# Windowed attention with normed q and k: probabilities normalised ahead of their turns, output formed feature-major

### What does this kernel compute?

```python
def _L0_ffn_ref(x, wqkv, q_scale, k_scale, wo, ...):      # DIM 128, 8 heads of 64, WINDOW 64
    def local_attention(q, k, v):
        b, h, n, d = q.shape
        w = n // WINDOW
        bq = q.reshape(b, h, w, WINDOW, d) * QK_SCALE
        ...
        bk, bv = (look_around(bk), look_around(bv))       # the block before, and its own: 128 keys
        sim = jnp.einsum('bhwid,bhwjd->bhwij', bq, bk)
        mask = (i < j) | (i > j + WINDOW) | (j == -1)
        sim = jnp.where(mask, -jnp.finfo(sim.dtype).max, sim)
        attn = jax.nn.softmax(sim, axis=-1)
        out = jnp.einsum('bhwij,bhwjd->bhwid', attn, bv)
        return out.reshape(b, h, n, d)

    def _layer(x, ...):
        h = shift_token(x)
        q, k, v = jnp.split(h @ wqkv, 3, axis=-1)
        ...
        q = l2norm(q) * qs
        k = l2norm(k) * ksc
        q, k = rotary_xpos(q, k)
        o = local_attention(q, k, v)
        x = x + o.transpose(0, 2, 1, 3).reshape(b, n, INNER) @ wo
        ...                                               # then a gated feed-forward part
        return x
    for l in range(2):
        x = _layer(x, ...)
    return x

x = L0_attn_x                                             # 4 x 1024 x 128
x = x + 0.5 * _L0_ffn_ref(_layernorm(x), ...)
x = x + _L0_attn_ref(_layernorm(x), ...)                  # another attention, of 16 heads, window 32
x = x + 0.5 * _L0_ffn_ref(_layernorm(x), ...)
...                                                       # mixture, linear attention, mixture
```

### What was edited?

ScalarE's exponentials also write the sum of each row (`accum_out`) to `rec2`. VectorE takes the reciprocals of these sums and multiplies the probabilities with them in SBUF, once for each half of the heads, before TensorE turns them. The products with the values exchange their operands: the values are the stationary operand, without their column of ones, the turned probabilities move, and the result lies feature-major in the bank that the second turn of probabilities used. So the turn of the output, the reciprocals and the normalisation from PSUM behind the values are gone, and ScalarE copies `oT` straight from the products. In VectorE's order the normalisations stand behind the rotary product of q, with the sums of q between them and the norm of k behind them. In the feed-forward part some semaphores are merged into one, with the same waits in number and order.

```diff
--- before.py
+++ after.py
@@ -260,7 +260,7 @@
             "h_turn", "q_mm", "k_mm", "v_mm", "q_turn", "k_turn", "scores", "p0_turn", "p1_turn", "values", "o_turn", "y_mm",
             "h_act", "h_dve", "q_sq", "k_sq", "q_ln", "k_ln", "q_rn", "k_rn", "qT", "kT", "exp0", "exp1", "pT0", "pT1",
             "v", "oT", "q_cos", "q_sin", "q_ss", "k_ss", "q_ssm", "k_ssm", "k_norm", "max0", "max1", "rec", "osb", "res",
-            "q_sum", "q_done", "k_rot", "k_done", "va", "vw0", "vw1")}
+            "norm0", "norm1", "rec0", "rec1", "q_sum", "q_done", "k_rot", "k_done", "va", "vw0", "vw1")}
         n_w = {k: 0 for k in W}
         moved = sem("moved")
         n_moved = [0]
@@ -283,7 +283,7 @@
             p0 = n_prep[0]
             n_prep[0] += 1
             for name in W:
-                n_w[name] += NT
+                n_w[name] += 0 if name in ("osb", "o_turn", "rec") else NT
 
             def inside(u):
                 return 0 <= u < NT
@@ -368,7 +368,7 @@
                         last.then_inc(W["scores"], 1)
 
                     def p0_turn(u):
-                        after(pe, "exp0", u)
+                        after(pe, "norm0", u)
                         after(pe, "h_act", u + 3)
                         after(pe, "h_dve", u + 3)
                         for s in range(4):
@@ -376,7 +376,7 @@
                         last.then_inc(W["p0_turn"], 1)
 
                     def p1_turn(u):
-                        after(pe, "exp1", u)
+                        after(pe, "norm1", u)
                         after(pe, "oT", u - 1)
                         for s in range(4):
                             last = nc.tensor.transpose(psP[:, 1, s * P:(s + 1) * P], prob[:, 1, s, :], idt[:])
@@ -387,26 +387,19 @@
                         after(pe, "pT1", u)
                         after(pe, "v", u)
                         pe.wait_ge(W["va"], landed(u))
-                        after(pe, "res", u - 1)
-                        for q in range(2):
-                            for s in range(4):
-                                for blk in range(2):
-                                    r = blk * BQ
+                        after(pe, "oT", u - 1)
+                        for s in range(4):
+                            for blk in range(2):
+                                for q in range(2):
+                                    r, z = blk * BQ, q * HD
                                     v = V if blk else VA
-                                    last = nc.tensor.matmul(psPO[r:r + BQ, 1 + q, s * (HD + 1):(s + 1) * (HD + 1)],
-                                                            probT[:, q, s, r:r + BQ], v[:, u % VRING, 2 * s + q, :],
-                                                            start=True, stop=True, tile_position=(0, r))
+                                    last = nc.tensor.matmul(psP[z:z + HD, 1, s * P + r:s * P + r + BQ], v[:, u % VRING, 2 * s + q, 0:HD],
+                                                            probT[:, q, s, r:r + BQ], start=True, stop=True, tile_position=(0, z))
                         last.then_inc(W["values"], 1)
-
-                    def o_turn(u):
-                        after(pe, "osb", u)
-                        for c in range(4):
-                            last = nc.tensor.transpose(psP[:, 1, c * P:(c + 1) * P],
-                                                       osb[:, 2 * c:2 * c + 2, :].rearrange("p h d -> p (h d)"), idt[:])
-                        last.then_inc(W["o_turn"], 1)
 
                     def y_mm(u):
                         after(pe, "oT", u)
+                        after(pe, "res", u - 1)
                         for c in range(4):
                             last = nc.tensor.matmul(psO[:, 260:260 + C], oT[:, c, :], wo_[:, c, :], start=(c == 0), stop=(c == 3))
                         last.then_inc(W["y_mm"], 1)
@@ -446,8 +439,6 @@
                             bias_mm()
                         if inside(i) and i > 0:
                             scores(i)
-                        if inside(i - 1):
-                            o_turn(i - 1)
                         if inside(i + 2):
                             v_mm(i + 2)
                         if inside(i - 1):
@@ -501,7 +492,7 @@
                         nc.scalar.copy(hB[64:128, (u // TPB) % 2, P * t + 1:P * t + P + 1], psP[64:128, 0, 0:P]).then_inc(W["h_act"], 1)
 
                     def oT_copy(u):
-                        after(act, "o_turn", u)
+                        after(act, "values", u)
                         after(act, "y_mm", u - 1)
                         nc.scalar.copy(oT[:].rearrange("p a n -> p (a n)"), psP[:, 1, :]).then_inc(W["oT"], 1)
 
@@ -510,7 +501,7 @@
                         after(act, f"p{q}_turn", u - 1)
                         for s in range(4):
                             last = nc.scalar.activation(prob[:, q, s, :], psS[:, q, s * P:(s + 1) * P], ACT.Exp,
-                                                        bias=negmax[:, q, s:s + 1])
+                                                        bias=negmax[:, q, s:s + 1], accum_out=rec2[:, q, s:s + 1])
                         last.then_inc(W[f"exp{q}"], 1)
 
                     def pT_copy(u, q):
@@ -606,17 +597,12 @@
                         nc.vector.tensor_scalar(ss[:, a * HG:(a + 1) * HG], ss[:, a * HG:(a + 1) * HG], 1e-24, None,
                                                 ALU.max).then_inc(W[x + "_ssm"], 1)
 
-                    def reciprocals(u):
-                        after(dve, "values", u)
-                        o = psPO[:, 1:3, 0:4 * (HD + 1)].rearrange("p q (s d) -> p q s d", d=HD + 1)
-                        nc.vector.reciprocal(rec2[:], o[:, :, :, HD]).then_inc(W["rec"], 1)
-
-                    def normalise(u):
-                        after(dve, "rec", u)
-                        after(dve, "o_turn", u - 1)
-                        o = psPO[:, 1:3, 0:4 * (HD + 1)].rearrange("p q (s d) -> p q s d", d=HD + 1)
-                        nc.vector.tensor_tensor(osb[:].rearrange("p (s q) d -> p q s d", q=2), o[:, :, :, 0:HD],
-                                                rec2[:].unsqueeze(3).to_broadcast([P, 2, 4, HD]), ALU.mult).then_inc(W["osb"], 1)
+                    def normalise(u, q):
+                        after(dve, f"exp{q}", u)
+                        nc.vector.reciprocal(rec2[:, q], rec2[:, q]).then_inc(W[f"rec{q}"], 1)
+                        after(dve, f"rec{q}", u)
+                        nc.vector.tensor_tensor(prob[:, q], prob[:, q], rec2[:, q].unsqueeze(2).to_broadcast([P, 4, P]),
+                                                ALU.mult).then_inc(W[f"norm{q}"], 1)
 
                     def h_copy(u):
                         after(dve, "h_turn", u)
@@ -673,6 +659,8 @@
                     h_copy(3)
                     dve.wait_ge(W["q_sq"], base["q_sq"] + 3)
                     rotary(2, 0, t1, "q_cos", "q_done")
+                    normalise(0, 0)
+                    normalise(0, 1)
                     sums(2, 0, "q")
                     k_norm(2)
                     floor(2, 0, "q")
@@ -683,12 +671,8 @@
                             kT_copy(i)
                         if inside(i + 2):
                             sums(i + 2, 1, "k")
-                        if inside(i - 1):
-                            reciprocals(i - 1)
                         if inside(i + 2):
                             floor(i + 2, 1, "k")
-                        if inside(i - 1):
-                            normalise(i - 1)
                         if inside(i + 3):
                             h_copy(i + 3)
                         if inside(i):
@@ -697,7 +681,13 @@
                         if inside(i + 2):
                             after(dve, "q_sq", i + 2)
                             rotary(i + 2, 0, t1, "q_cos", "q_done")
+                        if inside(i):
+                            normalise(i, 0)
+                        if inside(i + 2):
                             sums(i + 2, 0, "q")
+                        if inside(i):
+                            normalise(i, 1)
+                        if inside(i + 2):
                             k_norm(i + 2)
                             floor(i + 2, 0, "q")
                         if i == NT - 1:
...
@@ -1302,18 +1292,18 @@
                         dve.wait_ge(F["stats"], parts)
                         parts4 = st4[:, ts].rearrange("p t a (k c) -> p t (a k) c", c=3)
                         nc.vector.tensor_reduce(mean[:, ts], parts4[:, :, :, 1], AX.X, ALU.add)
-                        nc.vector.tensor_reduce(var[:, ts], parts4[:, :, :, 2], AX.X, ALU.add).then_inc(F["spread"], 1)
-                        dve.wait_ge(F["spread"], gbase + g + 1)
-                        nc.vector.tensor_scalar(mean[:, ts], mean[:, ts], 0.25, None, ALU.mult).then_inc(F["halves"], 1)
+                        nc.vector.tensor_reduce(var[:, ts], parts4[:, :, :, 2], AX.X, ALU.add).then_inc(F["moment"], 1)
```

(18 more changed lines are left out.)

### Where does the old version spend its time?

The page is one execution under the profiler, slowest core; times in us unless marked ns, Lnnn a source line. Parts: engine busy times, 40 slices in busy tenths (PEclk is TensorE's granted clock), DMA queues, the critical chain, the costliest instruction groups (busy, mean ns, idle before and its releaser), DMA issues. The chain is left out here.

```text
span 2715.3 us, 76948 instructions
## 1 busy us (share of the span) xinstructions
PE 2252.1 (83%) x28564; PEld 1626.8 (60%) x28564; DVE 1937.3 (71%) x4911; ACT 1453.7 (54%) x4074; POOL 1289.4 (47%) x1351
## 2 busy tenths in 40 slices
PE   2999888999779999999899978999793481997084
PEld 1777685777666777776577766777682251554042
DVE  5777676777665676676777766777686872897982
ACT  2788636888446665665688834888542011333011
POOL 1777515777453333333677713777550172112056
PEclk9999999999889999999899989999996595999577
DMA  2111111111112222221111110111104022001012
GB/s 82 34 39 37 31 40 26 39 38 37 59 39 64 58 57 58 57 57 49 29 38 37 37 51 12 37 38 39 28 1 122 10 42 43 2 2 42 22 29 34
DMA packets 119038, 108.40 MB, mean 40 GB/s; under 512 B 39568, under 2 KB 96912, under 8 KB 117904
## 3 DMA queue, kind: packets, MB, share of 16 engines
q1 hardware_dynamic: 107408, 95.10, 13.7%
q0 software_dynamic: 11264, 8.40, 2.2%
HBM read 27.01 MB, written 12.58 MB: 15 GB/s over the span
## 5 line engine op out<-in xcount | busy, mean ns | idle before, releaser
L728 POOL TENSOR_TENSOR t<-qn,comb 128x512 f32<-128x512 f32 x256 | 321.9, 1280 | 133.9 <-DVE qn L635 133.9
L714 POOL TENSOR_TENSOR t<-t 128x256 f32<-128x256 f32 x256 | 180.8, 728 | 264.7 <-DVE t L584 264.7
L1099 POOL TENSOR_TENSOR qk<-t 128x512 f32<-128x512 f32 x128 | 161.4, 1284 | 300.4 <-issue 277.9
L512 ACT ACTIVATE prob<-psS,negmax 128x128 f32<-128x128 f32 x1024 | 279.3, 392 | 3.5 <-DVE negmax L629 3.4
L593 DVE COPY kRs<-psS 128x512 f32<-128x512 f32 x128 | 88.5, 691 | 214.1 <-PE psS L346 214.1
L1011 DVE TENSOR_TENSOR t<-psF,VA 128x1024 f32<-128x1024 f32 x128 | 155.7, 1218 | 83.2 <-PE psF L841 79.0
L519 ACT COPY probT<-psPO 128x512 f32<-128x512 f32 x256 | 149.0, 583 | 67.0 <-PE psPO L375 65.8
L714 POOL TENSOR_TENSOR qk<-t 128x256 f32<-128x256 f32 x256 | 183.0, 739 | 0.3
L601 DVE TENSOR_REDUCE ss<-sq 128x8 f32<-128x512 f32 x256 | 172.7, 675 | 11.0 <-ACT sq L472 11.0
L584 DVE TENSOR_TENSOR t<-psF,comb 128x512 f32<-128x512 f32 x256 | 173.6, 678 | 6.4 <-ACT sq L472 5.0
L629 DVE TENSOR_REDUCE negmax<-psS 128x4 f32<-128x512 f32 x256 | 164.5, 683 | 8.6 <-PE psS L365 7.0
(11 more groups left out here) (349 smaller groups left out, 6396.4 us busy)
## 6 DMA issues: line engine op xcount, KB each, us to landing
VA<-V SPq DMA_DIRECT2D x256, 130.0 KB, 2.4
VW<-V SPq DMA_DIRECT2D x256, 65.0 KB, 2.2
VW<-V SPq DMA_DIRECT2D x256, 32.5 KB, 1.9
comb<-in_rope_a SPq DMA_DIRECT2D x4, 1024.0 KB, 6.7
yd<-Z SPq DMA_DIRECT2D x8, 512.0 KB, 3.3
H<-Z SPq DMA_DIRECT2D x128, 31.8 KB
WA<-in_wqkv SPq DMA_DIRECT2D x3, 768.0 KB, 4.3
E<-in_ew SPq DMA_DIRECT2D x2, 1024.0 KB, 7.3
```

The lines of the kernel that those rows point to most:

```text
L512: last = nc.scalar.activation(prob[:, q, s, :], psS[:, q, s * P:(s + 1) * P], ACT.Exp, bias=negmax[:, q, s:s + 1])
L714: return nc.gpsimd.tensor_tensor(out[:, a, :, 32 * h:32 * h + 32], x[:, a, :, 32 * h:32 * h + 32], y[:, a, :, 32 - 32 * h:64 - 32 * h], AL ...
L728: last = nc.gpsimd.tensor_tensor(out[:, 1], qn[:, 1], comb[:, u % TPB, x, 1].unsqueeze(1) .to_broadcast([P, HG, HD]), ALU.mult)
L1099: last = nc.gpsimd.tensor_tensor(qk2[:, u % 2, :, :, 32 * h:32 * h + 32], t1[:, :, :, 32 * h:32 * h + 32], t2[:, :, :, 32 - 32 * h:64 - 32 ...
```

### How fast was the old version?

| | |
|---|---|
| time, median of 3 runs | 2716.71 us (2715.61 to 2716.83) |
| the profiled execution | 2717.1 us, span 2715.3 us |
| PE busy | 2252.1 us (83%) |
| DVE busy | 1937.3 us (71%) |
| ACT busy | 1453.7 us (54%) |
| POOL busy | 1289.4 us (47%) |
| mean granted clock of TensorE, share of full | 0.922 |
| 150 to 300 us: reciprocal, `rec<-psPO` 128x8, DVE | 206 ns |
| 150 to 300 us: `osb<-psPO,rec` 128x512, DVE | 677 ns |
| a read of VectorE's accumulator (another stage), 128x1 | 83 ns |
| 150 to 300 us: DVE idle until k's turn was there | 29.0 us in 17 units |

### Faster or slower?

Change in run time: +5.2%.

The kernel takes 2855.93 us after the change (2855.7 to 2858.71), against 2716.42 us before: 1.0515 times as long, 95% interval 1.0499 to 1.053. The span of the profiled execution grew by 138.7 us, from 2715.3 to 2854.0 us, and nearly all of that lies in the four stretches of the windowed attention: from the first row maxima of a stretch to its last (31 steps from one unit to the next) the four together took 1054.9 us before and 1184.6 us after, 129.7 us more. In the kernel before they run from 62.7 to 326.4, 435.3 to 699.2, 1311.8 to 1575.5 and 1684.4 to 1948.0 us, so the second lies later and the third earlier than was given above.

A forecast was written before the change was run, and what follows sets the result against it. The prediction took a ring through all engines as the bound: terms summing to 10.8 us, taken as 10.2, so 1.9 us more in 124 steady units, about +235 us. It forecast 2945 us, range 2835 to 3055.

The forecast's parts named there:

- the ring: Windowed attention: a closed chain of waits through all engines, from one row maximum to the next, taken as 10.2 us a unit.
- ScalarE's queue: In a unit, ScalarE's work from the first probability copy to q's copy, after the logarithm: 1.79 us.
- took 0.6 off by judgement: Unit's sum of 10.8 us taken as 10.2, for overlap of TensorE's values and ScalarE's copies and for waiting copies closing up.
- the eight exponentials with their sums: ScalarE's exponentials in a unit, at full length plus a read each: 8 x (0.393 + 0.083) = 3.8 us.
- the 0.083 us borrowed from VectorE's read: Price of each exponential's sum write on ScalarE, taken from VectorE's read-out, the only one priced: 0.083 us.
- the term up to the second normalisation: Start of a unit's chain: first maximum 0.68 us, then exponentials with sums 3.8 us; 4.48 us together.
- TensorE alone sets the pace before: Windowed attention before the change: TensorE, busy or fed for nearly all of a unit's 8.33 us, is the limit.
- a unit loses 0.5 us with the four turns: Taking four turns from TensorE would shorten each unit by about 0.5 us if TensorE stayed the limit.
- the strongest way to the other side: Free sums, slack in the ring, TensorE still the limit, each unit 0.5 us shorter: 2655 us; chance of faster 0.04.

### Why was the prediction right in direction and too large in size, and where its steps failed?

The prediction was 2945 us, slower, with 2835 to 3055; 2855.93 us was measured, near the low end: 139 us more than before, where about 230 were forecast.

**The main cause.** The change puts the normalisation between the exponentials and the turns of the probabilities, and so into the ring that paces a unit. TensorE's second turn of probabilities starts 4.72 us after the row maxima instead of 3.84. The product for k behind it starts at 5.38 instead of 4.28, since k's norm stands behind the normalisations on VectorE. From there on nothing changed (4.05 us). A unit takes 9.43 us instead of 8.33, and the 124 steps from unit to unit make 130 of the 139 us. With the normalisations alone taken out, the kernel took 2718.94 us, as long as before; with only the first of the two taken out, 2854.06 us. So the second one alone is enough for the cost. It can't start before the last exponential of its half has written its sum, 3.72 us after the maxima, and it takes 0.81 us. Before the change the second turn started at 3.84 and hardly waited.

**Right: a ring through several engines decides, and it is longer than the unit before.** The prediction followed maxima, exponentials, second normalisation, k's norm, copies and scores, and took 10.2 us for it. It was 3.78 us to the second normalisation, 0.81 for it, 0.79 until TensorE's product for k and 4.05 to the next maxima: 9.43. Luck had a part. Behind the second normalisation the prediction summed 5.43 us over ScalarE's queue and took 0.6 off by judgement, which leaves 4.83; the runs had 4.84, by another way.

**Mis-sized: the eight exponentials with their sums.** The prediction took full length plus a read for each, 3.8 us. They took 2.90 us, from 209.39 to the end of the last read at 212.29, though a read lasts 0.22 us on the page of the profile, longer than the 0.083 us borrowed from VectorE's read. Exponentials overlap, and the next one starts while the read runs: the pitch (from one start to the next) is 0.34 us instead of 0.25, so a read adds 0.09 us. The exponentials started 0.82 us after the maxima, and the term up to the second normalisation was 3.78 us instead of 4.48. This term is nearly the whole error of the ring. The Trainium skill, in "ScalarE: Activation LUTs", section "What ACT_TABLE_LOAD costs", gives 280 ns + 0.833 ns a column for such an instruction and about 93 ns of overlap between neighbours. The rows here agree with the first (384 to 393 ns on the mean, 387 by the formula) and not with the second: 393 ns long and 252 ns apart without the read, these overlap by 141 ns. With the reads taken away the kernel took 2840.79 us, 15 us less, and a steady unit 9.41 us instead of 9.43: they are a small part, since VectorE's first normalisation, held beside GpSimd (1.03 us instead of 0.69), took their place.

**Wrong edge: ScalarE's queue.** The prediction let the ring close over the logarithm of q and the two copies of turned probabilities to q's copy, 4.39 us with the scores. In the kernel after, TensorE's own way from the product for k (turn, values, scores, 4.05 us) was the last to end: q's copy ended at 216.28, and the scores began at 216.67. The edge over ScalarE exists all the same: with k's norm moved ahead of the normalisations, the floor of q's sums came late and held the logarithm and the copies, the way from the product for k to the next maxima took 4.65 us, the unit 10.74 us and the kernel 3016.21 us.

**Wrong: TensorE alone sets the pace before, and a unit loses 0.5 us with the four turns.** TensorE was busy for 148 of 150 us before the change (150 to 300 us), but its product for q starts 2.11 us after the row maxima with or without those turns, since VectorE's rotary product of q, which frees the bank, stands behind the maxima. Both kernels had 0.23 us from the end of that rotary product to the product for q; with the turns TensorE came there just then, without them it waited. The 0.5 us was also read low: the turns were busy for 11.8 us in 18 units, 0.66 us each. Without the normalisations the unit was 8.33 us, exactly as before, and the kernel 2718.94 us, and not the 2655 us named as the strongest way to the other side. With that rotary product moved ahead of the maxima as well it took 2701.56 us: part of the time of the turns then showed.

**Not in the prediction: VectorE and GpSimd hold each other.** In the kernel after it cost no time on the ring: GpSimd's sums of q stretched from 1.41 to 1.89 us, but GpSimd then idled 1.49 us for k's norm. It decided what reorderings and removals bring: with k's norm moved ahead, the second normalisation took 1.64 us instead of 0.69 and the floor 1.23 instead of 0.16. My expectations missed it.

What stays open: whether an order of the steps exists in which the change is faster than before. None that was tried kept the normalisations and gained. No run kept the first normalisation and left out the second, so that the first one costs nothing by itself is not shown; nor did one take the reads and the first normalisation away together.

### What carries over to other kernels?

Work moved ahead of a consumer is priced by the ring it enters: measure each engine's step from one fixed event of the unit, before and after, and see which edge is last; the idle time of the engine that takes the work is no cover. A busy TensorE is no proof that its instructions are the limit, so test whether its start times stay when instructions go away. Before a step is moved earlier on VectorE, see what it releases on GpSimd, and which of VectorE's steps in SBUF will then fall beside it: here that turned an expected gain of 28 us into a loss of 160.

### What did the hardware show that was not expected?

A VectorE product of two SBUF tensors, 128x512 in float32, took 0.69 us alone and up to 1.65 us beside GpSimd's 128x512 products. A 128x8 operation with a constant, in and out of SBUF, took 0.16 us alone and 1.23 us there. VectorE's 128x512 products with one input in PSUM kept 0.67 to 0.69 us in all kernels. GpSimd's pair of 128x256 sums took 1.89 us instead of 1.41 when a normalisation fell on it. The starts of the held instructions fit a turn-taking, each waiting for the other's instruction in progress to end; that is read from the lengths, not shown by a run made for it. The Trainium skill, in "GPSIMD Engine Reference", section "Specifications", says that GpSimd's access to SBUF is shared with VectorE and contended by VectorE instructions with two SBUF inputs or in a two-port mode. The traces agree for the products (1.64 us with two SBUF inputs, 0.68 with one in PSUM). The 128x8 operation has one SBUF input, and no run here shows in which mode it ran.

A read of ScalarE's accumulator was 0.22 us long and added 0.09 us to the pitch of 128-column exponentials (0.34 us instead of 0.25).

In the kernel with both k's norm and the product for k moved ahead, TensorE's granted clock fell to 0.50 of full (1.2 of 2.4 GHz) for about three microseconds in 31 units, after a part of the unit in which it was busy for 2.39 of 4.00 us. Each such unit took 1.58 us longer. In the steady units of the change itself, with TensorE busy for 139 of 150 us, the clock stayed full.
